# Expert tiles of 256 rows with transposed gate and up products, and weights copied on chip

## The edit

- A tile has 256 rows, and a capacity of 256 rows more per expert; there are 40 tiles in 5 rounds of 8, in place of 72 in 4.5 rounds of 16.
- The gate and up products have the weights as the stationary operand, in chunks of 128, 128 and 96 of the 352 columns, and 256 rows moving. They come out transposed, in the order in which the down product takes them, and the three hidden transposes of a tile are gone.
- The weights of a tile's expert, both float32r parts (2 x 128 x 704 values), are copied within SBUF by two transfers into one of four buffers, which reuse arrays of attention. Addresses of the stationary operand are thus constants.
- The down product follows one tile behind the gate and up products, not two. SiLU is taken in two pieces, of 512 and 256 columns, results in two of 128.
- All router work of the last sequence uses bank 7, which holds the transposed rows too, with TensorE's waits ahead of the transposes of tiles 2, 4, 5 and 6.

```diff
+TB = 2
+TR = TB * 128
+CAP = NTOK + TR
+
+NX = 4
+NB = 2 * NX
+
+NWT = 4
+TILES = (TOPK * NTOK + E * (TR - 1)) // TR
+SPARE = TILES - TOPK * NTOK // TR
+PADS = (E + SPARE) * TB
+XS_ROWS = E * CAP + SPARE * TR
 Y_ROWS = TOPK * NTOK + PADS * 128
 SCATTERS = QT * TOPK
-
-NB = 2 * NX
...
+ROUNDS = TILES // NB - 1
+assert TILES == (ROUNDS + 1) * NB
+
+NR = NTOK // TR
+
+
+FULL = -(-(TOPK * (B - 2) * T - E * (TR - 1)) // TR)
+EARLY = 2 * NB
...
-        ys, hid, hidT = carve(pr_flat, [(NX, D), (2, IP), (2, IP)])
-        sg, = carve(p13_flat, [(2, I)])
-
-
-        xs_0, = carve(wgu_in[:, :, :].rearrange("p a n -> p (a n)"), [(NX, ROW)])
-        xs_1 = sb("xs_1", [128, NX, ROW])
+        ys, hid = carve(pr_flat, [(NX * TB, D), (2, IC * TR)])
+        sg, = carve(p13_flat, [(2, IC * TR)])
...
+        xsT = [q[:, 0, :].rearrange("p (a n) -> p a n", n=TR) for q in qT]
+
+        wt = [[w[:, 0:2 * I] for w in pair] for pair in
+              (wq_sb, wvo_sb, [k[:, :, :].rearrange("p a n -> p (a n)") for k in kT], (vwh, vwl))]
+        wgu_flat = [w[:, :, :].rearrange("p e n -> p (e n)") for w in wgu_sb]
...
+        y_bank, xT_bank = bank[0][:, 0:TR], bank[7][:, 0:TR]
+        gu_bank = [bank[1:4], bank[4:7]]
...
-            return bank[1] if isinstance(b, int) and b == B - 1 else b_bank
-
-
-
-
-
+            return b_bank
...
+            def load_weights(g, i, e):
+                k = i % NWT
+                if isinstance(g, int) and g * NB + i < NWT:
+
+                    sp.wait_ge(*((pe_q, H * B), (pe_vw, 8 * B), (pe_s, QT * H * B), (pe_av, H * B))[k])
+                else:
+
+                    sp.wait_ge(m_u, g * NB + i - NWT + 1)
+                for part in range(2):
+                    sp.dma_start(wt[k][part].bitcast(F32), wgu_flat[part][:, bass.ds(e * (2 * I), 2 * I)].bitcast(F32)
+                                 ).then_inc(wt_in[k], 16)
+
+            def load_tiles(g, start, n, rows_too=True, weights_too=True):
+                if rows_too:
+                    rows = table_entries(row_tab, g * NB + start, n, XS_ROWS - TR)
+                if weights_too:
+                    e = table_entries(e_tab, g * NB + start, n, E - 1)
                 for i in range(n):
-                    load_tile(g, start + i, rows[i])
+                    if rows_too:
+                        load_tile(g, start + i, rows[i])
+                    if weights_too:
+                        load_weights(g, start + i, e[i])
...
+            load_tiles(0, 0, NX, weights_too=False)
+            load_tiles(0, NX, NX, weights_too=False)
+            sp.wait_ge(pool_gu, E)
+            load_tiles(0, 0, NX, rows_too=False)
+            load_tiles(0, NX, NX, rows_too=False)
+            load_tiles(1, 0, NX)
...
             def results(g, i):
-                pool.wait_ge(m_ys, g * NB + i + 1)
-                if not isinstance(g, int):
-                    passed(pool)
-                pool.indirect_dma_start(
-                    y_dram[:, :], bass.IndirectOffsetOnAxis(ap=xs[i][:, D:D + 1].bitcast(I32), axis=0),
-                    ys[:, i % NX, :], None).then_inc(y_out[i], 16)
+                for m in range(TB):
+                    pool.wait_ge(m_ys, (g * NB + i) * TB + m + 1)
+                    if not isinstance(g, int):
+                        passed(pool)
+                    at = xs[i][:, m * ROW + D:m * ROW + D + 1].bitcast(I32)
+                    pool.indirect_dma_start(
+                        y_dram[:, :], bass.IndirectOffsetOnAxis(ap=at, axis=0),
+                        ys[:, i % NX * TB + m, :], None).then_inc(y_out[i], 16)
...
-                pe.transpose(bank[0][:, 0:D], xs[i][:, 0:D], ident).then_inc(m_xT, 1)
-
-            def m_product(g, i, e, up):
-                if not up:
-                    pe.wait_ge(m_xTl, g * NB + i + 1)
-                at = e * (2 * I) + (I if up else 0)
-                pairs(bank[(4 if up else 2) + i % 2][:, 0:I], [x[:, i % 2, :] for x in xsT],
-                      [w[:, bass.ds(at, I)] for w in wgu_flat]).then_inc(m_u if up else m_g, 1)
-
-            def m_hidden_t(g, i):
+                for m in range(TB):
+                    last = pe.transpose(xT_bank[:, m * 128:(m + 1) * 128], xs[i][:, m * ROW:m * ROW + D], ident)
+                last.then_inc(m_xT, 1)
+
+            def m_product(g, i, up, c, rest=None):
+
+                n = min(128, I - c * 128)
+                at = (I if up else 0) + c * 128
+                banks = gu_bank[i % 2]
+                if c == IC - 1:
+                    out = banks[1][0:n, (TR if up else 0):(2 * TR if up else TR)]
+                else:
+                    out = banks[2 if up else 0][:, c * TR:(c + 1) * TR]
+                return pairs(out, [w[:, at:at + n] for w in wt[i % NWT]], [x[:, i % 2, :] for x in xsT], rest)
+
+            def m_gates(g, i):
+                j = g * NB + i
+                pe.wait_ge(wt_in[i % NWT], 32 * (g * (NB // NWT) + i // NWT + 1))
+                pe.wait_ge(m_xTc, j + 1)
+                m_product(g, i, False, 0, (m_xTl, j + 1))
+                m_product(g, i, False, 1).then_inc(m_g, 1)
+
+            def m_ups(g, i):
+                m_product(g, i, False, 2)
+                m_product(g, i, True, 2).then_inc(m_gu, 1)
+                m_product(g, i, True, 0)
+                m_product(g, i, True, 1).then_inc(m_u, 1)
+
+            def m_down(g, i, e):
                 j = g * NB + i
                 pe.wait_ge(m_hid, j + 1)
                 if not (isinstance(g, int) and j < 1):
-                    pe.wait_ge(m_hTc, j)
-                for c in range(IC):
-                    last = pe.transpose(bank[6][:, c * 128:(c + 1) * 128],
-                                        hid[:, i % 2, c * 128:(c + 1) * 128], ident)
-                last.then_inc(m_hT, 1)
-
-            def m_down(g, i, e, last_tile=False):
-                j = g * NB + i
-                if last_tile:
-                    pe.wait_ge(m_hTc, j + 1)
-                if not (isinstance(g, int) and j < 1):
-                    pe.wait_ge(m_ys, j)
-                for c in range(IC):
-                    last = pe.matmul(bank[7][:, 0:D], hidT[:, i % 2, c * 128:(c + 1) * 128],
-                                     wd_flat[:, bass.ds(e * (IC * D) + c * D, D)], start=(c == 0),
-                                     stop=(c == IC - 1))
+                    pe.wait_ge(m_ys, TB * j)
+                for m in range(TB):
+                    for c in range(IC):
+                        n = min(128, I - c * 128)
+                        last = pe.matmul(y_bank[:, m * 128:(m + 1) * 128],
+                                         hid[0:n, i % 2, c * TR + m * 128:c * TR + (m + 1) * 128],
+                                         wd_flat[0:n, bass.ds(e * (IC * D) + c * D, D)],
+                                         start=(c == 0), stop=(c == IC - 1))
                 last.then_inc(m_y, 1)
 
             def tile(g, i):
                 return (g + i // NB, i % NB)
 
             def expert_round(g, first, last):
-                for i in range(REST if last else NB):
+                for i in range(NB):
                     if i % 4 == 0:
                         e = (list(e) if i else []) + list(experts(g * NB + i, 4))
-                    if not (last and i == REST - 1):
+                    if first and i in (1, 3, 4, 5):
+
+                        pe.wait_ge(*{1: (dve_x2, B), 3: (act_xn2T, B), 4: (dve_lg, B), 5: (dve_placed, B + 1)}[i])
+                    if not (last and i == NB - 1):
                         m_transpose(*tile(g, i + 1))
-                    m_product(g, i, e[i], False)
-                    if i == 0 and not first:
-                        old = experts(g * NB - 2, 2)
                     if first and i == 1:
                         pe.wait_ge(act_oT, B)
-                    m_product(g, i, e[i], True)
+                    m_gates(g, i)
+                    if i == 0 and not first:
+                        old = experts(g * NB - 1, 1)
+                    if first and i == 3:
+                        pe.wait_ge(m_xTl, i + 2)
+                        logits(B - 1, False)
+                    m_ups(g, i)
+                    if first:
+                        if i in (0, 2, 4):
+                            pe.wait_ge(m_xTl, i + 2)
+                        if i == 0:
+                            residual(B - 1, False)
+                        elif i == 2:
+                            normed(B - 1, False)
+                        elif i == 4:
+                            ranks(B - 1, False)
                     if not (first and i == 0):
-                        m_hidden_t(*tile(g, i - 1))
-                    if not (first and i < 2):
-                        m_down(*tile(g, i - 2), old[i] if i < 2 else e[i - 2])
-                    if isinstance(g, int):
-                        if (g, i) == (0, 0):
-                            residual(B - 1, False)
-                        elif (g, i) == (0, 4):
```

(179 more changed lines are left out.)

36 lines of the change are left out of this document (11 added, 25 removed).

## The program it belongs to

```python
x = x + attention(layernorm(x), Wq, bq, Wkv, bkv, Wo)
xf = layernorm(x).reshape(4096, 128)
probs = softmax(xf @ Wr)                       # 9 experts
topk_w, topk_idx = top_k(probs, 2)             # weights divided by their sum
gate   = silu(xf @ Wg[e])                      # Wg: (9, 128, 352)
hidden = gate * (xf @ Wu[e])                   # Wu: (9, 128, 352)
out    = sum over the token's experts e of topk_w * (hidden @ Wd[e])   # Wd: (9, 352, 128)
x = x + out
```

## Where the time went without the edit

| what | value |
|---|---|
| time, median of 3 runs | 648.34 us (645.45 to 649.42) |
| the profiled execution's own time | 647.59 us |
| its span | 645.6 us |
| TensorE matmul busy in it | 600.5 us, 93% |
| VectorE, ScalarE, GpSimd busy | 69%, 62%, 64% |
| mean granted TensorE clock | 0.981 of full speed |
| moved by transfers | 30.78 MB, mean 48 GB/s |
| one indirect store of 128 result rows, on GpSimd | 0.96 us |

### Profiler output for the unedited kernel

The page is one execution under the profiler, slowest core; times in us unless marked ns, Lnnn a source line. Parts: engine busy times, 40 slices in busy tenths (PEclk is TensorE's granted clock), DMA queues, the critical chain, the costliest instruction groups (busy, mean ns, idle before and its releaser), DMA issues.

```text
span 645.6 us, 13783 instructions
## 1 busy us (share of the span) xinstructions
PE 600.5 (93%) x3787; PEld 524.5 (81%) x3788; DVE 447.4 (69%) x1432; ACT 400.5 (62%) x1095; POOL 413.8 (64%) x503
## 2 busy tenths in 40 slices
PE   7999999999989999998999999999999999999950
PEld 6788888788768878876887888788799999999940
DVE  5767776776767777675777777787589666656626
ACT  3877776677667767765776776567644444444420
POOL 4999974696479569746855974785555744435430
PEclk9999999999999999998999999999999999999985
DMA  9221500000000000000000000002013232212129
GB/s 270 84 69 46 124 1 2 10 26 1 3 22 13 1 9 25 0 2 18 17 1 1 29 4 1 18 18 67 22 34 88 84 101 58 66 58 65 34 75 345
DMA packets 34859, 30.78 MB, mean 48 GB/s; under 512 B 4880, under 2 KB 31216, under 8 KB 34800
## 3 DMA queue, kind: packets, MB, share of 16 engines
q1 hardware_dynamic: 30160, 20.51, 11.4%
q0 software_dynamic: 4352, 8.99, 4.1%
q10 hardware_dynamic: 288, 0.66, 0.4%
HBM read 17.93 MB, written 12.21 MB: 47 GB/s over the span
## 4 chain that ended last, share of the span: by engine, by line
PE 72%; DVE 12%; issue 5%; ACT 4%; DMA 2%; POOL 2%; SPq 1%; DVEq 0%; ACTq 0%; POOLq 0%
PE bank L532 12%; PE bank L536 11%; PE bank L533 11%; PE bank L640 8%; PE bank L833 6%; PE bank L661 5%; PE bank L822 3%; PE bank L665 3%; PE bank L659 2%; PE bank L657 2%; PE bank L658 2%; PE bank L611 2%; PE bank L666 1%; DVE pr L1117 1%; PE bank L807 1%
## 5 line engine op out<-in xcount | busy, mean ns | idle before, releaser
L917 ACT ACTIVATE pr<-pr,nmax 128x128 f32<-128x128 f32 (+3 forms) x256 | 141.8, 555 | 96.1 <-DVE nmax L1117 95.5
L438 POOL TENSOR_TENSOR pr<-pr,rinv 128x128 f32<-128x128 f32 (+2 forms) x192 | 115.4, 630 | 43.3 <-DVE rinv L1124 42.9
L1117 DVE CUSTOM_DVE_ANT_0 pr<-bank,cst 128x128 f32<-128x128 f32 (+3 forms) x256 | 114.2, 488 | 4.4 <-PE bank L536 1.3
L640 PEld LDWEIGHTS bank<-cst,pr 128*128 128x128 f32 x640 | 73.2, 141 | 20.8 <-issue 9.1
L431 POOL TENSOR_TENSOR qT<-qT_in,qT 128x512 fp32r<-128x512 f32 x64 | 82.6, 1290 | 5.2
L640 PE MATMUL bank<-cst,pr 128*128 128x128 f32 x640 | 81.2, 273 | 2.6 <-DVE nmax L1117 2.6
L429 POOL CAST qT<-qT_in 128x512 fp32r<-128x512 f32 x64 | 39.6, 619 | 67.6 <-DVE qT_in L1105 67.5
L1105 DVE SCALAR_TENSOR_TENSOR qT_in<-bank,bq_sb,pe_sb 128x512 f32<-128x512 f32 x64 | 48.0, 749 | 48.2 <-PE bank L536 41.3
L416 POOL DMA_INDIRECT xs_dram<-payload,slot x64 | 63.7, 995 | 17.3 <-issue 14.7
L532 PE MATMUL bank<-kT,qT 128*128 128x256 f32 (+2 forms) x192 | 70.1, 365 | 1.4 <-POOL qT L431 0.8
L533 PE MATMUL bank<-kT,qT 128*128 128x256 f32 (+2 forms) x192 | 65.0, 338 | 0.0
(11 more groups left out here) (181 smaller groups left out, 1516.2 us busy)
## 6 DMA issues: line engine op xcount, KB each, us to landing
wgu_in<-xs_dram SPq DMA_DIRECT2D x40, 65.0 KB
xs<-xs_dram SPq DMA_DIRECT2D x32, 65.0 KB, 1.9
x_all<-L_attn_x SPq DMA_DIRECT2D x8, 256.0 KB, 5.1
out<-x_all SPq DMA_DIRECT2D x8, 256.0 KB, 6.6
wgu_in<-L_ffn_Wg SPq DMA_DIRECT2D x9, 176.0 KB, 2.4
wgu_in<-L_ffn_Wu SPq DMA_DIRECT2D x9, 176.0 KB, 2.6
wd_sb<-L_ffn_Wd SPq DMA_DIRECT2D x2, 576.0 KB, 6.3
xs_dram<-payload,slot POOLq DMA_INDIRECT x64
```

Of the source, the lines that this page charges most:

```text
L438: pool.tensor_tensor(p, p, rinv[:, h % 2, qt:qt + 1].broadcast_to((128, (qt + 1) * 128)), ALU.mult).then_inc(pool_pn, 1)
L640: last = pe.transpose(t_bank[j][:, n * 128:(n + 1) * 128], pr[:, h % 2, PR[qt] + kt * 128:PR[qt] + (kt + 1) * 128], ident)
L917: act.activation(p, p, ACT.Exp, bias=nmax[:, h % 2, qt:qt + 1], scale=-1.0, accum_out=rsum[:, h % 2, qt:qt + 1]).then_inc(act_p, 1)
L1117: dve.tensor_tensor_reduce(out=pr[:, h % 2, PR[qt]:PR[qt + 1]], in0=s_bank[qt], in1=cst[:, C_MASK + T - w:C_MASK + T], scale=-SCALE, scala ...
```

## Forecast, written ahead of the run

The stage after attention was taken as bound by TensorE; 2.6 us saved on tiles, against 2 to 3 us of router stalls and a 1.5 us longer end, made net +1 us: 649.5 us, range 642 to 662.

## Timing with the edit

Change in run time: +0.65%.

The changed kernel takes 651.67 us (median of 20 runs, 647.75 to 656.58), the kernel before, measured beside it, 648.44 us (645.45 to 649.66). The ratio is 1.0065, with a 95% interval of 1.0049 to 1.0082: 3.2 us more by the medians, and a wider spread.

The account below looks back on a forecast made before the run.

Parts of the forecast that it names:

- a 256-row tile takes 3.66 us: Stage after attention: 2.10 us products, 0.22 row transposes, 1.34 down instructions; 40 tiles make 146.4 us, 2.6 less.
- The distance scaled from a 352-column product to a 256-column one: TensorE's products after attention: 0.16 us scaled by 256/352 gives 0.117 us from one 256-column product to the next.
- the gain per row is given back by computing 80 small tiles' worth where 72 were computed: Stage after attention: 40 large tiles compute 80 small ones instead of 72, leaving 2.6 us less in all.
- the weight copies stay hidden: Expert tiles: 2.1 us of copies plus 1.08 of rows and results, 3.2 us, fit under a tile's 3.66.
- The rate that the forecast used, 345 GB/s at full share: Transfer engines: the last stage's 255 GB/s at a share of 0.74 taken as about 345 GB/s when full.
- the router's waits cost 2 to 3 us more: Last sequence's router, in six long tiles: TensorE waits for VectorE ahead of the transposes, 2 to 3 us of stalls.
- the end is 1.5 us longer: Kernel's end: twelve down instructions instead of six (0.67 us), two indirect stores of 0.96 us instead of one.
- the strongest way to be slower: Expert stage: copies at only 250 GB/s, 3.96 us of transfers per tile, 12 us more, 661 us; no separate chance.
- three tiles of lead: Weight copies: four buffers give three tiles of lead, so the copies should stay hidden; no time of its own.

## Looking back

### Why the time fell in the range, and which steps of the forecast missed

The main cause of the measured +0.65%, 648.44 to 651.67 us, is a new wait: SyncE issues transfers in order, and the change put weight copies, which wait for TensorE's products, ahead of the nine stores of padding rows, and these ahead of the row load of tile 12. That load was issued 11.6 us after the copies before it (in the profiled execution), TensorE stood still for 3.25 us (2.96 in another profiled execution), and then ran one tile at half clock (granted clock 0.50): 6.2 us (5.8) in that one place. With the nine stores spread over three places of the queue the kernel took 648.14 us, ratio 1.0009 to the kernel before; with 18 stores in the place of nine it took 659.58 us and the gap was 8.16 us.

The forecast was 649.5 us, no change, in a range of 642 to 662 us. The measured 651.67 us lies within it, but in part by luck: the sum held no term for this wait, and a saving that it did not hold either stood against it. Step by step:

- Forecast: a 256-row tile takes 3.66 us, and 40 of them 146.4 us, 2.6 us less than 72 small ones. Outcome: measured 3.69 us, 147.6 us against 149.0, 1.4 us less. The distance scaled from a 352-column product to a 256-column one held (0.117 forecast, 0.12 measured); 0.03 us per tile times 40 is the rest.
- Forecast: the gain per row is given back by computing 80 small tiles' worth where 72 were computed. Outcome: it held, and it is why the change brings nothing even without the gap. A large tile saves 0.45 us against two small ones, 40 tiles save 18 us, and eight small tiles' worth more cost 8 x 2.07 = 16.6. With the stores spread and the last four tiles left out, which hold no token of this input, the kernel took 634.0 us, 2.1% below the kernel before. That is not yet a gain of the large tiles alone: this input leaves four of the 72 small tiles empty as well, and without them the kernel before would take about 640 us (an estimate, 4 x 2.07 us less).
- Forecast: the weight copies stay hidden. Outcome: they did. With copies for the first four tiles only, the kernel took 647.85 us instead of 648.14. The rate that the forecast used, 345 GB/s at full share, was near what the copies reached: 284 GB/s at a share of 0.84 is 338. The Trainium skill, page "DMA: Bandwidth & Descriptors", section "Where 436 GB/s comes from", puts the bound of transfers within SBUF at 435 GB/s; no run here came to it.
- Forecast: the router's waits cost 2 to 3 us more. Outcome: the waits did. TensorE waited 3.3 us for the router in its first six tiles (1.3, 1.0, 0.5 and 0.5 us), and 1.15 us in the kernel before (0.40 and 0.75). VectorE ended these waits in both kernels, while the forecast said of the kernel before that it did not. That is 2.2 us more; the stretch as a whole grew by 1.5 us beyond the steady distance of the tiles. What the forecast missed is the saving beside it: the kernel before lost another 3.1 us around its changes of round, every 16 tiles, and the changed kernel lost nothing there.
- Forecast: the end is 1.5 us longer. Outcome: measured 2.0 us. In both kernels the last down product waits for ScalarE to empty the one bank that both use, 0.65 us before and 0.97 after; that is 0.3 of the 0.5 us.
- Forecast: the strongest way to be slower is transfers at their limit. Outcome: this was the wrong rival, and the step whose mechanism failed. The capacity of the transfer engines was reckoned, the order of issue was not. The forecast gave three tiles of lead to the buffers, but the row load of tile 12 had to pass five register loads and nine stores, 11.6 us, behind a copy that itself was released only four tiles ahead. This step, missing from the sum, is 6.2 us in the profiled execution; the forecast's total was still only 2.2 us off, since the 3.1 us of the changes of round were missing with the other sign, and since the medians show less of the gap than the profiled execution, as said next.

What stays open: the profiled executions show 5.8 and 6.2 us around tile 12, while the kernel with spread stores is 3.5 us (against 651.67) or 4.6 us (against 652.79, the changed kernel measured again) faster by the medians, and 3.6 or 2.9 us by the ratios to the kernel before beside each. The changed kernel's runs spread from 647.5 to 656.6 us, and their mean granted clock from 0.983 to 0.969. The profiled execution, at 0.973, has two half-clock stretches in attention and one behind the gap; the fastest, at 0.983 and a span of 645.7 us, has by its mean clock none or nearly none of them. That is an estimate; no trace shows whether in such an execution the gap is shorter, or the half clock does not follow it. Of the profiled executions' difference of 7.3 us (645.6 to 652.9), 1.6 us lie in attention, which the change leaves alone: the changed kernel's execution has one half-clock stretch more there, and another execution of the same kernel has not. What cost the kernel before 3.1 us around its changes of round was not tested.

### What to carry to other kernels

A queue of transfers is a resource of its own: before work is added to it, list what is issued in order, what each entry waits for, and how many tiles ahead of its use the last one is reached; a rare block of stores put behind an entry that waits for the compute engine costs as much of its length as the lead of the transfer behind it does not cover. Here that was 3.25 of 11.6 us, and nine more stores then cost nearly their whole length: 4.9 us of issue, 5.2 us of gap. When larger tiles are faster per row, count the tiles that are computed, padding and spare ones too, at both sizes before anything else. Where a stretch is scored for new waits, subtract those that it had, and look also for the distances that are already longer than the steady one in the kernel before.

### What the runs showed of the hardware

- A stop of TensorE of 2.96, 3.25 or 8.16 us was each time followed by half clock (granted clock 0.50, 256-column products 0.21 us apart instead of 0.12) for about one tile, which then took 6.39 to 6.42 us instead of 3.69. Waits of up to 1.4 us in the router's part left the granted clock at 1.00. So the gap of 3.25 us cost 6.2 us, nearly twice its length; a gap of 8 us cost no more at half clock than one of 3. The two levels, 1.2 and 2.4 GHz, are those that the Trainium skill, page "TensorE: Matmul & The Clock Gate", section "What's actually happening", states; the distances agree with them.
- In attention, which the change leaves alone, the seven profiled executions had none, one or two half-clock stretches, and each made attention about 1.7 us longer (first tile at 460.8, 462.5 to 463.2, and 464.0 to 464.2 us). Two single executions can differ by this much with no change in the code.
- On SyncE a transfer mostly took 0.33 to 0.57 us to issue, at times up to 1.46 us, and a load of three or four table entries into registers 0.44 to 2.08 us. Five such loads were half of the 11.6 us. The Trainium skill, page "DMA: Bandwidth & Descriptors", section "Latency and other measured facts", gives a floor of about 600 ns for `tensor_load`. If that is the load meant here, two of the five pieces were below it (0.44 and 0.58 us, by the chain's account), and the longest was 2.08 us.
- Copies within SBUF at 2,816 bytes per partition ran beside float32r and float32 matmuls with no effect on them: 869 matmul instructions in 100 us with the copies, 871 without. All transfers together moved 284 GB/s with the copies and 77 without, so the copies had about 207 of it.
